# Two banks at a time on VectorE: exponentials of a full attention shared between two engines

## The chip, the cores and the metric

The kernel runs on one core of a Trainium2 chip. The metric is the device time of one execution in microseconds; the median of three runs stands for a kernel. The profile is that of one execution, with times from the start of its span.

## What is computed

A layer of a transformer on 2048 tokens of width 128, in float32: a causal attention of 16 heads with a head width of 8, in which query, key and value are the normalised input itself; a mixture of 8 experts, of which each token takes two; a full attention with projections; a second pass through the same experts. Each is added to its input, and each takes the layer norm of it.

```python
x = x + attn_a(layernorm(x))      # causal, q = k = v = layernorm(x)
x = x + ffn(layernorm(x))         # 8 experts, top 2
x = x + attn_b(layernorm(x))      # full: softmax(q k^T / sqrt(8)) v, then w_proj and bias
x = x + ffn(layernorm(x))
```

The change touches the full attention, `attn_b`: 16 heads x 2048 x 2048 scores, an exponential of each, a sum weighted by them over the values, and the quotient.

## The kernel before

The engines' programs are written out by hand in one block per engine, with semaphores between them. Every engine takes its own instructions in order. `n = 0` is the causal attention and `n = 1` the full one; both use the same functions.

**Tiling.** The 2048 queries are cut into four blocks of 512 (`BLK`), the 16 heads into four groups of four. A block with a group is a segment (`SEGS`), numbered q, so there are 16, with four groups per block. In the full attention a segment goes through 16 tiles of 128 keys. A segment with a key tile is a step (`STEPS[1]`, 256 of them, numbered st), with t the key tile within its segment. In each step the four heads are handled as two pairs (`pr` 0 and 1), and a score pair has the number idx = 2 st + pr.

**A step.** TensorE computes the scores of a pair into two banks of PSUM, 512 columns for each head (`scores`, L1376). ScalarE takes the exponential of both banks in one instruction of 1024 columns and writes it to a ring in SBUF (`attention_exps`, L769). TensorE multiplies it with the values (`values`, L1408) and sums over the steps of a segment in bank 6 or 7; the trace lists each of these float32 products as two records, eight a step. Three slots of two banks hold scores (`SLOTS`): the scores of idx go into slot idx % 3 and so wait until idx - 3 has been read (L1361 to L1364).

**Sharing.** The list `vector_steps` names the steps in which VectorE helps: nine in the causal attention and 69 in the full one. There ScalarE computes only the first head of the second pair, 512 columns, and VectorE the second head, by eight passes (`exp_pass`, k = 0 to 7): it takes the scores out of PSUM, scaled and clamped (L996, after which the bank is free), rounds to a power of two (L1002), takes the fraction (L1005), builds the power by a shift of integers (L1008), and evaluates a polynomial (L1012 to L1030), the last pass writing to the ring. Four buffers in `temps` hold what lies between. `PASS_AT` says how many rounds after st - 2 each pass stands in VectorE's program.

**The order.** TensorE's program goes in rounds p (L1444 to L1452): scores of the first pair of step p + 2, values of the first pair of step p, values of the second pair of step p - `late`, scores of the second pair of step p + 2. `LATE` is 3 in the full attention, so that VectorE has time; it falls to 0 at the end. VectorE's program goes through the same rounds (L1033 to L1067): in each come first what belongs to ends of segments, then the router's work, then the passes of `exp_pass`.

**Ends of segments and blocks.** When a segment's sum is done, VectorE copies it out of PSUM (`evict`, L943), TensorE transposes it (`turn`, L1416), and VectorE divides by the sums (`normalise`, L949 and L960). After the fourth group of a block TensorE transposes the block (`turn_attention`, L1423) and multiplies it with the projection (`project`, L1430), VectorE adds it to x (L970) and takes the layer norm; TensorE transposes again (L1279) and computes the router's logits (`route`, L1437), and VectorE chooses the experts (`router`, `slots` at L1123 to L1131, `token_weights` at L1106 to L1114), with the ranks from TensorE in between (`rank_products`). `TOP_AT`, `WEIGHTS_AT` and `SECOND_AT` are the rounds or steps of these. GpSimd (POOL) adds the bias to x and sends rows on to the experts.

## Time and profile before

| | |
|---|---|
| Median of three runs | 1077.91 us (1077.34 to 1078.38) |
| The profiled execution | 1080.84 us |
| Its span, first to last instruction | 1078.6 us |
| Full attention, first exponential to the end of the last | 476.87 to 926.31 us |

The profile's page gives, per engine, the busy time and its share of the span. The full attention is a little over two fifths of the span, and it is the only stage whose work the change moves, so the rows below were taken from that stretch for the most part. PE is TensorE's matmuls and PEld its weight loads, DVE is VectorE, ACT is ScalarE. An instruction's recorded time runs from its start to its last write: on ACT, PE and DVE the next one often starts before that, so the distance between two starts, and not the duration, is what one costs its engine.

### The profile page before, as it was taken

The numbers are of one execution on the slowest core, as the hardware profiler recorded it, in microseconds if no ns is written. First come the engines' busy times: TensorE is split into PE (matmuls) and PEld (weight loads), VectorE is DVE, ScalarE is ACT, GpSimd is POOL, SyncE is SP. The second block draws the span as 40 slices with busy tenths as digits, with TensorE's granted clock in tenths as the row PEclk, the third lists the DMA queues.
The fourth block names the chain that finished last, engine by engine and source line by source line (L and its number), as shares of the span: only waits on it lengthen the run. The fifth ranks groups of instructions, "written<-read, shape, count | busy, mean of one in ns | idle before, by whom it ended". The sixth has DMA issues, their size and how long they took to land.

```text
span 1078.6 us, 20234 instructions
## 1 busy us (share of the span) xinstructions
PE 933.5 (87%) x7039; PEld 383.5 (36%) x7039; DVE 692.5 (64%) x1845; ACT 818.2 (76%) x1028; POOL 262.7 (24%) x366
## 2 busy tenths in 40 slices
PE   2999999999719998669999999999999999629992
PEld 1222222222219997322222222222222222229992
DVE  7263523565535665478998778877887788336654
ACT  2899999999604454179999999999999999315541
POOL 1432451133234555000100012000300040035552
PEclk9999999999959999789999999999999999859996
DMA  7979721643201111379000000000000031101114
GB/s 197 228 218 284 220 74 50 221 131 89 75 29 45 50 55 47 103 238 166 9 9 8 10 11 26 9 2 1 22 1 2 1 99 40 39 31 49 55 50 136
DMA packets 77210, 84.33 MB, mean 78 GB/s; under 512 B 7583, under 2 KB 65288, under 8 KB 77064
## 3 DMA queue, kind: packets, MB, share of 16 engines
q1 hardware_dynamic: 65240, 59.03, 19.7%
q0 software_dynamic: 10848, 23.23, 7.2%
q8 instruction: 50, 0.82, 0.3%
q10 hardware_dynamic: 1040, 0.98, 0.3%
q14 instruction: 32, 0.26, 0.1%
HBM read 38.72 MB, written 44.30 MB: 77 GB/s over the span
## 4 chain that ended last, share of the span: by engine, by line
PE 63%; DVE 12%; ACT 12%; issue 5%; DMA 5%; POOL 2%; SPq 0%; ACTq 0%; DVEq 0%; POOLq 0%
PE ps L1408 25%; PE ps L1376 18%; ACT ring L769 11%; PE ps L1520 5%; PE ps L1511 3%; PE ps L1512 3%; PE ps L1513 3%; DMA choice_rows<-ring,row_out 2%; POOL slot_rows L634 1%; PE ps L1416 1%; PE ps L1501 1%; DMA ring<-slot_rows,row_in 1%; PE ps L1290 1%; DVE temps L996 1%; PE ps L1437 1%
## 5 line engine op out<-in xcount | busy, mean ns | idle before, releaser
L769 ACT ACTIVATE ring<-ps 128x1024 f32<-128x1024 f32 (+3 forms) x832 | 696.8, 1047 | 24.0 <-PE ps L1376 23.4
L1408 PE MATMUL ps<-ring,vs 128*32 128x512 f32 (+3 forms) x3328 | 438.4, 583 | 0.0
L1376 PE MATMUL ps<-qa,ka 51*128 51x512 bf16 (+4 forms) x1664 | 284.6, 376 | 26.9 <-ACT ring L769 8.5
L1376 PEld LDWEIGHTS ps<-qa,ka 51*128 51x128 bf16 (+1 forms) x1664 | 72.6, 93 | 424.1 <-ACT ring L769 396.0
L782 ACT ACTIVATE ring<-ps 128x256 f32<-128x256 f32 (+1 forms) x114 | 52.0, 456 | 121.3 <-PE ps L1513 117.5
L1408 PEld LDWEIGHTS ps<-ring,vs 128*32 128x32 f32 x3328 | 69.7, 108 | 118.1 <-issue 102.3
L996 DVE TENSOR_SCALAR temps<-ps 128x512 f32<-128x512 f32 x78 | 53.5, 686 | 71.8 <-PE ps L1376 71.7
L550 POOL TENSOR_SCALAR_AFFINE_SELECT ring<-ring 128x256 f32<-128x256 f32 x128 | 51.7, 410 | 177.2 <-ACT ring L769 175.6
L1511 PE MATMUL ps<-zgT,w_lower 128*128 128x256 f32 x304 | 90.7, 298 | 2.1 <-DVE zgT L1182 2.1
L673 POOL DMA_INDIRECT choice_rows<-ring,row_out x76 | 74.3, 978 | 73.8 <-DVE ring L1216 61.9
L1512 PE MATMUL ps<-zgT,upper 128*128 128x256 f32 x304 | 87.2, 287 | 0.0
L1513 PE MATMUL ps<-zgT,upper 128*128 128x256 f32 x304 | 86.5, 284 | 0.0
L1520 PE MATMUL ps<-wd,ring 128*128 128x128 f32 x608 | 75.0, 276 | 1.7 <-DVE ring L1204 1.7
L1520 PEld LDWEIGHTS ps<-wd,ring 128*128 128x128 f32 x608 | 70.8, 192 | 2.5 <-DVE ring L1204 2.4
L1204 DVE TENSOR_TENSOR ring<-ring,ps 128x256 f32<-128x256 f32 (+1 forms) x114 | 56.0, 507 | 23.5 <-ACT ring L782 22.1
L634 POOL DMA_INDIRECT slot_rows<-zx,slot_row x32 | 33.8, 1056 | 145.5 <-DVE z_second L1114 137.7
L943 DVE COPY out_room<-ps 128x512 f32<-128x512 f32 x32 | 22.0, 687 | 64.0 <-PE ps L1408 64.0
L1511 PEld LDWEIGHTS ps<-zgT,w_lower 128*128 128x128 f32 x304 | 58.9, 194 | 2.9 <-issue 2.9
L1030 DVE SCALAR_TENSOR_TENSOR ring<-temps 128x512 f32<-128x512 f32 x78 | 54.0, 692 | 8.2
L1512 PEld LDWEIGHTS ps<-zgT,upper 128*128 128x128 f32 x304 | 59.1, 195 | 0.0
L1513 PEld LDWEIGHTS ps<-zgT,upper 128*128 128x128 f32 x304 | 58.8, 193 | 0.0
L782 ACT ACT_TABLE_LOAD x38 | 48.8, 1283 | 10.0 <-DVE bounds L1144 9.3
(173 smaller groups left out, 853.7 us busy)
## 6 DMA issues: line engine op xcount, KB each, us to landing
slot_rows<-pad_rows SPq DMA_DIRECT2D x6, 2730.0 KB, 20.8
upper<-upper_weights POOLq DMA_DIRECT2D x16, 512.0 KB, 4.9
qa<-score_rows SPq DMA_DIRECT2D x62, 96.0 KB
ka<-score_rows SPq DMA_DIRECT2D x16, 288.0 KB, 5.7
upper_weights<-temps SPq DMA_DIRECT2D x16, 256.0 KB, 2.0
ring<-choice_rows SPq DMA_DIRECT2D x16, 256.0 KB, 4.9
score_rows<-zT SPq DMA_DIRECT2D x7, 384.0 KB, 3.3
score_rows<-ring SPq DMA_DIRECT2D x6, 384.0 KB, 3.0
```

The lines of the kernel that those rows point to most:

```text
L673: pool.indirect_dma_start(choice_dram[n], bass.IndirectOffsetOnAxis(ap=row_out[:, j:j + 1], axis=0), y[:, j, :], None).then_inc(s["sc"], 16)
L769: act.activation(probs[pr][:, st % depth, 0:heads, 0:w], ps[:, 2 * slot:2 * slot + heads, 0:w], ACT.Exp, scale=SCALE).then_inc(s["ex"], 1)
L782: act.activation(sg[:, fs, :], ps[:, fs, 0:UNIT], ACT.Silu).then_inc(s["sl"], 1)
L996: dve.tensor_scalar(a, ps[:, 2 * ((2 * st + 1) % SLOTS) + 1, :], SCALE * LOG2E, EXP_LOW, ALU.mult, ALU.max).then_inc(s["cl"], 1)
L1030: dve.scalar_tensor_tensor(out=probs[1][:, st % RING1, 1, :], in0=y, scalar=EXP_B, in1=a, op0=ALU.add, op1=ALU.mult).then_inc(s["dx"], 1)
L1204: dve.tensor_tensor(hT[:, fs, :], sg[:, fs, :], ps[:, fs, UNIT:2 * UNIT], ALU.mult).then_inc(s["h"], 1)
L1376: ins = pe.matmul(ps[:, 2 * slot + jj, 0:w], ka[rows, i, pr, P * t:P * (t + 1)], qa[rows, q % Q_RING, pr, BLK - w:BLK], start=True, stop=True)
L1408: ins = pe.matmul(ps[32 * h:32 * (h + 1), 6 + q % 2, BLK - w:BLK], vs[:, t, c0:c0 + 32], probs[pr][:, st % (RING0, RING1)[pr], j, 0:w], st ...
L1511: pe.matmul(dst, w_lower[:, e, c, fs], zgT[:, 0, :], start=True, stop=False)
L1512: pe.matmul(dst, upper[:, e, c, fs], zgT[:, 1, :], start=False, stop=False)
L1513: ins = pe.matmul(dst, upper[:, e, c, fs], zgT[:, 0, :], start=False, stop=True)
L1520: ins = pe.matmul(ps[:, 5, D * j:D * (j + 1)], hT[:, f, P * j:P * (j + 1)], wd[:, e, f, :], start=f == 0 and j == 0, stop=f == FCH - 1, sk ...
```

## The change

In the full attention (`n = 1`) a shared step's second pair is now VectorE's altogether: every pass of `exp_pass` works on both banks of the pair, 1024 columns, and ScalarE leaves that exponential out (`continue` in `attention_exps`). In detail:

- The shared steps of the full attention become 36 instead of 69, at key tiles that depend on the group; in blocks after the first these are tiles 2 and 12 in the first group, 4 and 10 in the second, 1, 7 and 13 in the third, 3 and 9 in the fourth. They lie at least six steps apart. The causal attention keeps its nine.
- The passes are spread over five rounds (`PASS_AT[1]`) and the values of the second pair come four rounds late instead of three (`LATE`), so that what follows the end of a segment moves by one round, `TOP_AT` with it.
- The intermediate results need buffers of 1024 columns. Two pairs come from `temps`, and the third from the room behind `zT`. For this `zT` is used in the full attention as two turning blocks of 512 columns, and holds the normalised sums, their transposes and the router's transposes of a block in turn; `out_room` becomes the end of the same tensor. The power of two (pass 3) is written to the ring itself, so the wait for a free ring slot moves from pass 7 to pass 3.
- Since ScalarE signals fewer exponentials, everyone who waits for its count asks `scalar_exps(idx)`, which leaves the shared ones out.

```diff
-LATE = (0, 3)
+LATE = (3, 4)
-TOP_AT = ((32, 57, 106), (78, 142, 206))
+TOP_AT = ((32, 57, 106), (79, 143, 207))
-PASS_AT = (0, 0, 0, 1, 1, 1, 2, 2)
+PASS_AT = ((0, 0, 0, 1, 1, 1, 2, 2), (0, 0, 1, 1, 2, 3, 3, 4))
 def vector_steps(n):
-        if t in ((2, 5, 13) if i == 0 and b > 0 else (2, 5, 11, 14) if i == 1 and b > 0 else (2, 5, 8, 11, 14)):
+        if t in (((3, 9, 15), (5, 11), (1, 7, 13), (3, 9)) if b == 0 else ((2, 12), (4, 10), (1, 7, 13), (3, 9)))[i]:
             chosen.append(st)
+def scalar_exps(idx):
+    return idx - sum(2 * st + 1 < idx for st in SHARED[1])
 def late(n, st):
-    return min(LATE[n] if n else max(0, min(LATE[1], since // 2)), (left + 1) // 2)
+    return min(LATE[n] if n else max(0, min(LATE[0], since // 2)), (left + 1) // 2)
...
-        zT = sb("zT", [P, N_TOK])
-        att = zT[:, :].rearrange("p (t d) -> p t d", d=D)
+        turned = sb("turned", [P, N_TOK + 3 * BLK])
+        zT = turned[:, 0:N_TOK]
...
-        out_room = sb("out_room", [P, 3 * BLK])
-        o_sb = out_room[:, 0:2 * BLK].rearrange("p (r n) -> p r n", n=BLK)
-        attT = out_room[:, 2 * BLK:3 * BLK]
+        out_room = turned[:, N_TOK:N_TOK + 3 * BLK]
+        o_sb = out_room[:, BLK:3 * BLK].rearrange("p (r n) -> p r n", n=BLK)
+        pairs = [turned[:, 2 * BLK:4 * BLK], temps[:, 0:2, :].rearrange("p r n -> p (r n)"),
+                 temps[:, 2:4, :].rearrange("p r n -> p (r n)")]
+        def turned_at(b):
+            return slice(BLK * (b % 2), BLK * (b % 2 + 1))
...
-                    pool.wait_ge(attn[1]["ex"], 20 + 24 * b)
+                    pool.wait_ge(attn[1]["ex"], scalar_exps(20 + 24 * b))
...
+                        if n == 1 and pr == 1 and st in SHARED[1]:
+                            continue
                         heads = 1 if pr == 1 and st in SHARED[n] else 2
...
                 def exp_pass(st, k):
                     m = shared_no(n, st)
-                    a, y, f, v = (temps[:, u, :] for u in ((0, 1, 2, 3), (2, 1, 0, 3))[m % 2])
+                    out_ = probs[1][:, st % RING1, 1, :]
+                    if n:
+                        out_ = probs[1][:, st % RING1, :, :].rearrange("p r n -> p (r n)")
+                        a, y, f = (pairs[u] for u in ((0, 1, 2), (2, 1, 0))[m % 2])
+                        v = out_
+                    else:
+                        a, y, f, v = (temps[:, u, :] for u in ((0, 1, 2, 3), (2, 1, 0, 3))[m % 2])
...
-                        dve.tensor_scalar(a, ps[:, 2 * ((2 * st + 1) % SLOTS) + 1, :], SCALE * LOG2E, EXP_LOW,
+                        bank = 2 * ((2 * st + 1) % SLOTS)
+                        from_ = ps[:, bank:bank + 2, :].rearrange("p r n -> p (r n)") if n else ps[:, bank + 1, :]
+                        dve.tensor_scalar(a, from_, SCALE * LOG2E, EXP_LOW,
                                           ALU.mult, ALU.max).then_inc(s["cl"], 1)
...
                     elif k == 3:
+                        if n == 1 and st < RING1:
+                            for g in range(2 if st < 5 else 3):
+                                for side in range(2):
+                                    dve.wait_ge(rows_w[side][g], 2 * 3 * 16)
+                        if n == 1 and st >= RING1:
+                            dve.wait_ge(s["v1"], st - RING1 + 1)
...
-                        dve.scalar_tensor_tensor(out=probs[1][:, st % RING1, 1, :], in0=y, scalar=EXP_B, in1=a,
+                        dve.scalar_tensor_tensor(out=out_, in0=y, scalar=EXP_B, in1=a,
                                                  op0=ALU.add, op1=ALU.mult).then_inc(s["dx"], 1)
...
-                            if st - 2 + PASS_AT[k] == p:
+                            if st - 2 + PASS_AT[n][k] == p:
...
-                        pe.wait_ge(s["ex"], idx - SLOTS + 1)
+                        pe.wait_ge(s["ex"], scalar_exps(idx - SLOTS + 1) if n else idx - SLOTS + 1)
...
-                        pe.wait_ge(s["ex"], 2 * st + pr + 1)
+                        if n == 0 or pr == 0 or st not in SHARED[1]:
+                            pe.wait_ge(s["ex"], scalar_exps(2 * st + pr + 1) if n else 2 * st + pr + 1)
```

## Rows read from the trace of the kernel before

**Rows 1.** Page, busy time of each engine, share of the span, instructions

```profile
PE 933.5 (87%) x7039; PEld 383.5 (36%) x7039; DVE 692.5 (64%) x1845; ACT 818.2 (76%) x1028; POOL 262.7 (24%) x366
```

**Rows 2.** Busy time by stretch: stretch, length, engines, granted clock, DMA share, GB/s

```profile
476.87:926.31 449.44, 438.45 (x3214) 101.65 (x3214) 366.93 (x754) 443.26 (x515) 41.08 (x39) 0.99 0.12 30
```

**Rows 3.** Chain that ended last, whole run: start, us, what

```profile
561.06 1.24 ACT ring L769
562.87 1.26 ACT ring L769
567.87 1.34 ACT ring L769
```

**Rows 4.** Groups by form, 476 to 923: busy us, mean ns, idle before

```profile
L769 ACT ACTIVATE ring<-ps 128x1024 f32<-128x1024 f32 x440 | 425.4, 1164 | 6.2 <-PE ps L1376 6.2
...
L1002 DVE TENSOR_SCALAR temps<-temps 128x512 f32<-128x512 f32 x69 | 30.5, 442 | 7.7 <-DVE temps L996 0.5
```

**Rows 5.** Timeline, ACT, 598 to 608: start, us, what, idle before

```profile
597.39 4.16 ACT L769 ACTIVATE ring<-ps 128x1024 f32<-128x1024 f32 x4
601.85 1.02 ACT L769 ACTIVATE ring<-ps 128x1024 f32<-128x1024 f32 x1 [0.29 <-PE ps L1376]
603.17 1.02 ACT L769 ACTIVATE ring<-ps 128x1024 f32<-128x1024 f32 x1 [0.29 <-PE ps L1376]
604.58 1.02 ACT L769 ACTIVATE ring<-ps 128x1024 f32<-128x1024 f32 x1 [0.39 <-PE ps L1376]
605.89 2.85 ACT L769 ACTIVATE ring<-ps 128x1024 f32<-128x1024 f32 x3 [0.29 <-PE ps L1376]
```

**Rows 6.** Timeline, PE, 600.9 to 606, at a block end

```profile
600.77 0.66 PE L1423 MATMUL ps<-ident,zT 128*128 128x128 f32 x4 [0.34 <-DVE zT L960]
601.36 0.39 PE L1376 MATMUL ps<-qa,ka 51*128 51x512 bf16 x2
...
602.67 0.39 PE L1376 MATMUL ps<-qa,ka 51*128 51x512 bf16 x2
...
604.09 0.39 PE L1376 MATMUL ps<-qa,ka 51*128 51x512 bf16 x2
```

**Rows 7.** Timeline, PE, 654.4 to 660.3, around a turn (L1416)

```profile
655.89 0.39 PE L1376 MATMUL ps<-qa,ka 51*128 51x512 bf16 x2
...
656.80 0.39 PE L1376 MATMUL ps<-qa,ka 51*128 51x512 bf16 x2
...
658.11 0.61 PE L1376 MATMUL ps<-qa,ka 51*128 51x512 bf16 x4
```

**Rows 8.** Chain, 648 to 657.5, between ACT's end and PE's scores

```profile
649.45 0.05 issue
```

**Rows 9.** Timeline, weight loads of PE, 648.5 to 653

```profile
649.49 0.10 PEld L1376 LDWEIGHTS ps<-qa,ka 51*128 51x128 bf16 x2 [0.42 <-ACT ring L769]
...
650.81 0.18 PEld L1376 LDWEIGHTS ps<-qa,ka 51*128 51x128 bf16 x4 [0.84 <-ACT ring L769]
```

**Rows 10.** Timeline, DVE, 649.3 to 655: first and last pass, eviction, next chain

```profile
649.41 0.69 DVE L996 TENSOR_SCALAR temps<-ps 128x512 f32<-128x512 f32 x1 [1.66 <-PE ps L1376]
...
653.64 0.69 DVE L1030 SCALAR_TENSOR_TENSOR ring<-temps 128x512 f32<-128x512 f32 x1
654.25 0.68 DVE L943 COPY out_room<-ps 128x512 f32<-128x512 f32 x1
654.85 0.68 DVE L996 TENSOR_SCALAR temps<-ps 128x512 f32<-128x512 f32 x1
```

**Rows 11.** Groups, whole span: an operation of 256 columns

```profile
L1182 DVE TENSOR_TENSOR zgT<-ps,zgT 128x256 fp32r<-128x256 f32 x40 | 17.0, 424 | 1.4
```

**Rows 12.** Timeline, DVE, 630 to 643: normalise's first, slots' first and last

```profile
630.65 0.25 DVE L949 RECIPROCAL rsum<-ps 128x16 f32<-128x16 f32 x1
...
634.22 0.19 DVE L1123 TENSOR_TENSOR left<-ps,base 128x32 f32<-128x32 f32 x1 [1.51 <-PE ps L1487]
...
635.10 0.15 DVE L1131 TENSOR_TENSOR base<-base,ps 128x8 f32<-128x8 f32 x1
```

More of the change, by code:

```diff
@@ L935, in attention_vector @@
                 s, NS = attn[n], len(STEPS[n])
-                dst = (x if n == 0 else att)[:, :, :].rearrange("p t (g j d) -> p t g j d", g=GROUPS, j=HG)
+                dst = (x[:, :, :] if n == 0 else zT[:, 0:2 * BLK].rearrange("p (t d) -> p t d", d=D)).rearrange(
+                    "p t (g j d) -> p t g j d", g=GROUPS, j=HG)
                 def evict(q):
@@ L959, in normalise @@
                     else:
-                        dve.tensor_tensor(dst[:, ts, i, :, :], o[:, :, :, 0:HD], r, ALU.mult).then_inc(s["on"], 1)
+                        at = slice(TPB * (b % 2), TPB * (b % 2 + 1))
+                        dve.tensor_tensor(dst[:, at, i, :, :], o[:, :, :, 0:HD], r, ALU.mult).then_inc(s["on"], 1)
                 def copy_attention(b):
                     dve.wait_ge(s_attT, b + 1)
-                    dve.tensor_copy(attT[:, :], ps[:, 7, :]).then_inc(s_attTc, 1)
+                    dve.tensor_copy(zT[:, turned_at(b)], ps[:, 7, :]).then_inc(s_attTc, 1)
                 def add_projection(b):
@@ L978, in copy_turned @@
                     dve.wait_ge(s_tp[2 * n + 1], b + 1)
-                    dve.tensor_copy(zT[:, BLK * b:BLK * (b + 1)], ps[:, 7, :]).then_inc(s_zT[2 * n + 1], 1)
+                    cols = turned_at(b) if n else slice(BLK * b, BLK * (b + 1))
+                    dve.tensor_copy(zT[:, cols], ps[:, 7, :]).then_inc(s_zT[2 * n + 1], 1)
                 def copy_logits(b):
@@ L1022, in exp_pass @@
                     else:
-                        if n == 1 and st < RING1:
-                            for g in range(2 if st < 5 else 3):
-                                for side in range(2):
-                                    dve.wait_ge(rows_w[side][g], 2 * 3 * 16)
-                        if st >= RING1:
+                        if n == 0:
                             dve.wait_ge(s["v1"], st - RING1 + 1)
                         dve.wait_ge(s["ch"], chain_ + 6)
-                        dve.scalar_tensor_tensor(out=probs[1][:, st % RING1, 1, :], in0=y, scalar=EXP_B, in1=a,
+                        dve.scalar_tensor_tensor(out=out_, in0=y, scalar=EXP_B, in1=a,
                                                  op0=ALU.add, op1=ALU.mult).then_inc(s["dx"], 1)
@@ L1422, in turn_attention @@
                     for j in range(TPB):
-                        ins = pe.transpose(ps[:, 7, P * j:P * (j + 1)], att[:, TPB * b + j, :], ident[:, :])
+                        at = TPB * (b % 2) + j
+                        ins = pe.transpose(ps[:, 7, P * j:P * (j + 1)], zT[:, P * at:P * (at + 1)], ident[:, :])
                     ins.then_inc(s_attT, 1)
@@ L1429, in project @@
                         dst = ps[:, 7, D * j:D * (j + 1)]
-                        ins = pe.matmul(dst, attT[:, P * j:P * (j + 1)], wproj[:, :], start=True, stop=True)
+                        at = TPB * (b % 2) + j
+                        ins = pe.matmul(dst, zT[:, P * at:P * (at + 1)], wproj[:, :], start=True, stop=True)
                     ins.then_inc(s_pj, 1)
@@ L1436, in route @@
                     for t in range(TPB * b, TPB * (b + 1)):
-                        ins = pe.matmul(ps[:, 7, EXPERTS * (t % TPB):EXPERTS * (t % TPB + 1)], zT[:, P * t:P * (t + 1)],
+                        at = TPB * (b % 2) + t % TPB if n else t
+                        ins = pe.matmul(ps[:, 7, EXPERTS * (t % TPB):EXPERTS * (t % TPB + 1)], zT[:, P * at:P * (at + 1)],
                                         rwT[:, :], start=True, stop=True)
```

## The prediction

> **What bounds the kernel now.** I read the page first: ScalarE (ACT), from which the change takes work, is busy for 76% of the span, TensorE (PE) for 87%, VectorE (DVE) for 64% [rows 1], a mean over stages that have little in common. So next the stretch of the second, full attention alone, from its first exponential to the end of its last: 449.4 us, with ACT busy for 443.3, PE for 438.5, DVE for 366.9 of it, at a granted clock of 0.99, so at the upper of its two levels (2.4 GHz) [rows 2]. There ACT and PE are almost level, so the next question is what each of them needs at the least.
>
> ACT: in the chain of the whole run two full exponentials (1024 columns) start 1.81 us apart (561.06 to 562.87), so one takes 0.905 us of ACT; a period of three steps with one half exponential takes 5.00 (562.87 to 567.87), so the half costs 5.00 - 5 x 0.905 = 0.475 [rows 3]. The recorded duration of a full one is longer (mean 1.164, [rows 4]) since ACT starts the next before the last is written; this D creeps up by about 0.0125 each (1.24 to 1.34 over eight, [rows 3]) and falls back to 1.02 when ACT has to wait [rows 5]. Floor of ACT now: 443 full x 0.905 + 69 half x 0.475 = 400.9 + 32.8 = 433.7. So 15.7 of the 449.4 us is ACT waiting. They stand at the ends of segments: a turn ahead of time-critical scores costs 0.41 (worked out below), eleven times, 4.5; a block end 2.2 in one run of steps (4.46 - 4 x 0.905, then 0.41, 0.50 and 0.41 [rows 5]) and about 1.0 in the rounds of the router's and rank products behind it, three times, 9.6; what is left, 1.6, is the start.
>
> Beside the starts that lie 1.32, 1.41 and 1.31 apart instead of 0.905 stands PE with turn_attention (itself held 0.34 by DVE) and project between the scores [rows 6]. PE's own round of four scores and eight value records takes 1.54 (656.80 to 658.11, and 0.61 - 0.38 = 0.23 on to the next pair, without a wait) [rows 7] against 1.81 for two exponentials: it has 0.27 to spare in a full step. What PE does besides, ACT sees only when that and the lead are used up.
>
> **The change, part by part.** Everything else in the program keeps its order: the first attention has the same nine shared steps, passes and lateness (LATE[0] is now the 3 that LATE[1] was), and the sum below is for the stage of 449.4 us alone.
>
> *Work taken from ACT.* 36 steps instead of 69 are shared, but in each ACT leaves out a whole exponential: 476 x 0.905 = 430.8, that is 2.9 less than 433.7. This is all that the change can give at ACT's pace; anything more must come out of the 15.7 of waits.
>
> *The slot.* There are three slots of two banks. Now VectorE holds one whole slot, and ACT, which skips it, comes to the next two score pairs 0.475 us sooner than before. Call the shared step s. The scores of the first pair of s+1 go into the slot that ACT's exponential of the second pair of s-1 frees. From its end: 0.05 to PE's start [rows 8], 1.32 from that score pair to the next one, which stands behind eight value records [rows 9], 0.39 for the scores and 0.10 to ACT (601.36 + 0.39, then 601.85) [rows 5, 6]: 1.86, plus D before it. ACT has by then only three exponentials between, 3 x 0.905 = 2.715. It waits D + 1.86 - 2.715: 0.17 at D = 1.02, 0.27 when D has crept to 1.12 after eight. Before, the half exponential lay in between (3.19), and there was no wait until D = 1.33. Bounds per step: 0.17, and 0.49 at the 1.34 of [rows 3]; since each wait sets D back I take 0.24: 36 x 0.24 = 8.6, new.
>
> *VectorE's chain.* Eight passes of 512 columns take 4.92 now (649.41 to the end of the one at 653.64) [rows 10]. A pass of the same kind at 256 columns takes 0.424 [rows 11] against 0.69: 1.04 ns a column, 0.53 for 512 more. Six passes grow by that, to 1.22. The two immediate ones with one SBUF source take 0.44 [rows 4] and run at about twice that pace; no row shows them wider. Bounds: nothing more, or 0.53 more; I take half the slope, 0.27, as the row itself is that much shorter. 4.92 + 6 x 0.53 + 2 x 0.27 = 8.64 us (8.1 to 9.2). The Trainium skill, VectorE: DVE Perf Modes, in its section on the TRN2 errata, has (N + 151)/0.96 ns for an fp32 operation of two tensors; the row of 0.69 agrees (0.691 by the formula), and by it an estimate for 1024 columns is 1.22, which leaves the sum as it is. Work of VectorE in all: 36 x 8.64 = 311 against 69 x 4.92 = 339, but in longer pieces.
>
> Who waits for the chain? The values of s, now four rounds late. From the scores of s to its values lie six steps less the end of a round: 11 x 0.905 + 0.24 = 10.2, less 0.39 for the scores and 0.5 for the half of the values that follows (of the 1.32 between two pairs), 9.3; 0.15 go for the two waits (0.05 and 0.10 as above). So 0.5 is left over 8.64, and 0.27 of PE's spare time before it matters. Evicting a segment (0.60, 654.25 to 654.85 [rows 10]) inside the chain is thus covered. Where evict and normalise (a reciprocal of 0.25 [rows 12] and a product of as much, 0.49) both lie inside, in the second group of each block, 1.09 - 0.77 = 0.32 is late, four times: 1.3. The chain at 90 (154, 218) has slots (1.0, 634.22 to the end of the one at 635.10 [rows 12]) and the token weights (five operations of that size, 0.6) in it, and as its next shared step is seven away the lead of ACT covers 0.57 more: 1.6 - 1.07 = 0.53, three times: 1.6. Together 2.9 (0 to 8).
> The first pass now holds the slot for 1.22 instead of 0.69. PE comes back for it 0.23 after the wait above, some 1.6 after the scores are there; covered unless VectorE is late by over 0.3, and a period leaves it 10.2 - 8.64 = 1.5 free.
>
> *Segment and block ends.* A turn costs PE 0.91 - 0.23 = 0.68 [rows 7], where 0.23 is the distance of two score pairs from above. Before, it fell ahead of the tight scores behind a shared step: 0.68 - 0.27 = 0.41 each. Now it falls where ACT has a lead, except in the third group of a block (shared at 1, 7, 13), where it comes just ahead of the tight pair: 0.68 - 0.27 = 0.41, four times, 1.6. At a block end no shared step lies between 2 and 12 any more: DVE is free and the 0.34 goes. Turn 0.68, turn_attention as much, project 1.42 - 0.23 = 1.19 [rows 6], less 3 x 0.27, less a lead of 0.67 (four exponentials, 3.62, less D = 1.10 and 1.85): 1.07. The router's products (eight records as project's, 1.09) two rounds after the shared step at 12, less 2 x 0.27: 0.55. Rank products (no row is nearer than the turn's 0.68) ahead of the tight pair: 0.41. 2.03 a block, 6.1. The start stays PE's; with the first shared step one later I take 1.5.
>
> *Nothing for:* the four rounds of lateness (one more slot of seven in use), the ring's wait moved to the fourth pass (values of s-7 are done one round before PE writes the scores of s), the bias additions of POOL, which count the fewer exponentials (their results are wanted tens of us later), and zT, cut to two turning blocks: reused two blocks later. SP's queue waits on scores as before; no DMA is moved. If one of these had no cover, it would show as a wait of ACT of about one step, 1.8.
>
> *Sum:* 430.8 + 8.6 + 2.9 + 1.6 + 6.1 + 1.5 = 451.5, against 449.4: +2.1. The profiled execution took 1080.84 with a span of 1078.6, and the median of the three runs is 1077.91; the difference goes on the median: **1080.0**. The gain of 2.9 and the 3.6 that the old waits lose (15.7 to 12.1) go into the new 8.6 at the shared steps.
>
> **Rivals.** *The lead suffices (faster).* If D stays at 1.02 (0.17 a step, 6.1), nothing is late on VectorE, and the block ends cost the 1.1 of PE alone: 430.8 + 6.1 + 1.6 + 3.3 + 1.5 = 443.3, 6.1 less than 449.4: 1071.8. For it: all the work removed from the tight rounds is real. Against: D creeps without exception between waits [rows 3].
> *The chain is too long (slower).* At 9.2, with the two immediate passes at the full price, the cover falls from 0.77 to 0.25. Plain chains still fit, but each with an evict (0.60) or a normalise (0.49) in it now makes the values of s late, and PE with them, and ACT at the tight pair right behind: eleven such by 0.3 (3.3), four by a further 0.5 (2.0), three by a further 0.5 (1.5): +6.8 over the forecast, 1086.7. It decides from a chain of about 8.9. For it: the chain before already ran without a pause into the next one (653.64, 654.25, 654.85 [rows 10]). Against: both passes read and write flat columns as they did.
>
> **How the numbers follow.** Forecast 0.65 (its own range 1077 to 1083), faster rival 0.20, slower rival 0.15. What a measurement of this kernel can tell from no change is about 0.2%, 2.2 us: 1075.8 to 1080.1. Of the forecast's 0.65 I put 0.34 inside that, 0.28 above, 0.03 below; the faster rival gives 0.18 faster and 0.02 same, the slower one 0.15 slower. Faster 0.21, same 0.36, slower 0.43. The range reaches to most of both rivals: 1073 to 1086.
>
> **What would show it.** Exponentials of the second attention: 476, all of 1024 columns. Behind each shared step one start of about 1.15 instead of 0.905, 36 times. Passes of 1.22 and 0.71; a chain of 8.6. The ends of the eleven segments without their 0.41. A stage of about 451. Wrong if ACT starts at 0.905 straight through the shared steps (then 1072), if the two immediate passes are near 0.97, or if PE is seen waiting for the last pass in plain stretches.

## The result, and the profile after

The changed kernel takes **1087.65 us** (median of four runs, 1087.14 to 1088.31), the one before 1077.62 in the same comparison (1076.68 to 1078.38): ratio 1.0085, interval 1.0068 to 1.0101. It is 0.85% slower; the forecast was 1080.0 with a range of 1073 to 1086. In after the exponentials are L780, the scores L1400, the values L1433, the eight passes L1018, L1024, L1027, L1036, L1040, L1044, L1048 and L1054, POOL's bias addition L701.

Page of after, busy times, which answers to [rows 1]:

```profile
PE 941.2 (87%) x7039; PEld 384.2 (35%) x7039; DVE 677.3 (62%) x1581; ACT 819.1 (75%) x992; POOL 261.3 (24%) x366
```

The second attention of after from the first exponential to the end of the last, as [rows 2]:

```profile
473.50:933.15 459.65, 448.46 (x3214) 103.11 (x3214) 350.74 (x489) 444.29 (x479) 40.74 (x39) 0.99 0.12 30
```

The stage went from 449.44 to 459.65 us: **+10.2**, at the same granted clock of 0.99. That is about the difference of the medians (+9.7 against the three runs ahead of the prediction, +10.0 here). The part ahead of the stage varies between profiles of kernels that are alike up to there (the stage begins at 473.50 here, at 476.87 in [rows 2]), so stages are compared below.

Groups by form in that stretch of after, as [rows 4]:

```profile
L780 ACT ACTIVATE ring<-ps 128x1024 f32<-128x1024 f32 x476 | 444.3, 1070 | 16.1 <-PE ps L1400 14.9
...
L1018 DVE TENSOR_SCALAR temps<-ps 128x1024 f32<-128x1024 f32 x18 | 22.0, 1224 | 44.1 <-PE ps L1400 44.1
...
L1054 DVE SCALAR_TENSOR_TENSOR ring<-temps,turned 128x1024 f32<-128x1024 f32 x18 | 22.0, 1223 | 0.5
...
L1024 DVE TENSOR_SCALAR temps<-turned 128x1024 f32<-128x1024 f32 x18 | 15.7, 874 | 1.9
L1024 DVE TENSOR_SCALAR temps<-temps 128x1024 f32<-128x1024 f32 x18 | 12.8, 711 | 1.9
```

All 476 exponentials are there, 36 skipped. Their pace is 0.904, so the floor is 430.3, and ACT waits for 29.2 us in distances of starts, where it had waited for 15.9. (The floor is what ACT would need if each exponential started 0.904 after the one before.) Two places hold most of it. First, the second pair behind a shared step. Timeline of after, ACT, behind step 115, from two windows; a line merges exponentials that follow each other, so the first line ends with the second exponential and the second line with the third:

```profile
680.36 2.04 ACT L780 ACTIVATE ring<-ps 128x1024 f32<-128x1024 f32 x2
...
680.36 3.10 ACT L780 ACTIVATE ring<-ps 128x1024 f32<-128x1024 f32 x3
```

The second exponential starts at 681.26 by its record; the third ends at 683.46 and lasts 1.02, so it starts at 682.43: 1.17 after the second instead of 0.904, a wait of 0.27. This is the tight pair: a wait of this kind stands behind every one of the 36 shared steps, 0.18 to 0.68 us (median 0.34, as late values and turns add to some), 11.6 in sum. Second, values that wait for VectorE. Waits of after in the stage (us in total, times, longest), and below them the chain of the stretch from 682 to 705:

```profile
ACT ring L780 <- PE ps L1400: 14.9, 43, 0.7
PEld ps L1433 <- DVE ring L1054: 8.8, 14, 1.1
```

```profile
687.96 0.99 PE ps L1433 x8
...
689.49 1.31 PE ps L1433 x8
...
699.72 1.09 PE ps L1433 x8
...
701.64 0.99 PE ps L1433 x8
```

Eight value records take 0.99 when nothing holds them (687.96, 701.64), 1.31 at 689.49, where the chain of step 115 has an eviction in it, and 1.09 at 699.72, where the chain of step 121 is a plain one of 8.55. In the records the late pair's first product starts 0.014 behind the first pair's; behind 23 of the 36 shared steps it starts later than that, by 0.1 (five) up to 1.28, 12.1 us in sum. It then starts 0.05 to 0.06 after the last pass ends.

The third thing was not looked for. Timeline of after, around a bias addition of POOL in the first block, to the values of the same step:

```profile
512.44 1.27 POOL L701 TENSOR_TENSOR x<-x,bias 128x512 f32<-128x512 f32 x1 [19.55 <-ACT ring L780]
...
512.79 1.48 DVE L1024 TENSOR_SCALAR temps<-turned 128x1024 f32<-128x1024 f32 x1
...
520.53 1.23 DVE L1054 SCALAR_TENSOR_TENSOR ring<-temps,turned 128x1024 f32<-128x1024 f32 x1
...
520.55 1.05 PE L1433 MATMUL ps<-ring,vs 128*32 128x512 f32 x4
...
521.81 1.05 PE L1433 MATMUL ps<-ring,vs 128*32 128x512 f32 x4 [0.21 <-DVE ring L1054]
```

The pass of 0.69 takes 1.48 while POOL adds the bias. The chain, which has an eviction and a normalisation in it as well, runs to 10.30, and the two pairs of values, 520.55 and 521.81, run one after the other, 2.24 instead of 0.99 to the next scores. All four bias additions lie on this second pass (1.33, 1.48, 1.49 and 1.58), which is why its mean above is 874.

The kernel before has such collisions too. Timeline of before, POOL and DVE:

```profile
495.83 1.31 POOL L692 TENSOR_TENSOR x<-x,bias 128x512 f32<-128x512 f32 x1 [64.01 <-ACT ring L769]
...
495.91 1.78 DVE L1020 SCALAR_TENSOR_TENSOR temps<-temps 128x512 f32<-128x512 f32 x1
```

The seventh pass takes 1.78 there instead of 0.69. Yet behind none of the 69 shared steps of before does the late pair start later than the first. So the collision is not new in after; that there is no room for it is.

### The profile page after: what moved, and what is told of

Its sections match the earlier page's. It is cut to its first block, busy times and chain, and to the rows that moved or that the text cites. A ratio compares the mean times of both kernels' runs of the same rounds, so it can differ in the third digit from the quotient of the medians.

```text
span 1084.9 us, 19707 instructions
## 1 busy us (share of the span) xinstructions
PE 941.2 (87%) x7039; PEld 384.2 (35%) x7039; DVE 677.3 (62%) x1581; ACT 819.1 (75%) x992; POOL 261.3 (24%) x366
## 4 chain that ended last, share of the span: by engine, by line
PE 63%; DVE 12%; ACT 11%; issue 6%; DMA 5%; POOL 2%; SPq 0%; ACTq 0%; POOLq 0%; DVEq 0%
PE ps L1433 26%; PE ps L1400 17%; ACT ring L780 10%; PE ps L1548 5%; PE ps L1539 3%; PE ps L1540 3%; PE ps L1541 3%; DMA choice_rows<-ring,row_out 2%; PE ps L1441 1%; POOL slot_rows L643 1%; DMA ring<-slot_rows,row_in 1%; PE ps L1529 1%; PE ps L1314 1%; PE ps L1465 1%; DVE zx L853 1%
## 5 line engine op out<-in xcount | busy, mean ns | idle before, releaser
L780 ACT ACTIVATE ring<-ps 128x1024 f32<-128x1024 f32 (+3 forms) x796 | 697.7, 1024 | 32.6 <-PE ps L1400 30.9
L1433 PE MATMUL ps<-ring,vs 128*32 128x512 f32 (+3 forms) x3328 | 450.0, 583 | 0.5 <-DVE ring L1054 0.5
L1400 PE MATMUL ps<-qa,ka 51*128 51x512 bf16 (+4 forms) x1664 | 282.8, 375 | 27.4 <-ACT ring L780 8.3
L1400 PEld LDWEIGHTS ps<-qa,ka 51*128 51x128 bf16 (+1 forms) x1664 | 71.0, 93 | 421.4 <-ACT ring L780 383.7
L1433 PEld LDWEIGHTS ps<-ring,vs 128*32 128x32 f32 x3328 | 72.8, 108 | 130.3 <-issue 93.3
L1539 PE MATMUL ps<-zgT,w_lower 128*128 128x256 f32 x304 | 90.5, 298 | 2.1 <-DVE zgT L1206 2.1
L1018 DVE TENSOR_SCALAR temps<-ps 128x1024 f32<-128x1024 f32 (+1 forms) x27 | 28.2, 1045 | 72.4 <-PE ps L1400 72.3
L955 DVE COPY turned<-ps 128x512 f32<-128x512 f32 x32 | 22.0, 686 | 68.4 <-PE ps L1433 68.4
L1539 PEld LDWEIGHTS ps<-zgT,w_lower 128*128 128x128 f32 x304 | 58.7, 193 | 2.9 <-issue 2.9
L630 POOL COPY z_second<-zx 128x512 f32<-128x512 f32 x6 | 3.7, 610 | 190.8 <-DVE zx L853 190.3
```

The costliest lines, as they stand in the source:

```text
L780: act.activation(probs[pr][:, st % depth, 0:heads, 0:w], ps[:, 2 * slot:2 * slot + heads, 0:w], ACT.Exp, scale=SCALE).then_inc(s["ex"], 1)
L1400: ins = pe.matmul(ps[:, 2 * slot + jj, 0:w], ka[rows, i, pr, P * t:P * (t + 1)], qa[rows, q % Q_RING, pr, BLK - w:BLK], start=True, stop=True)
L1433: ins = pe.matmul(ps[32 * h:32 * (h + 1), 6 + q % 2, BLK - w:BLK], vs[:, t, c0:c0 + 32], probs[pr][:, st % (RING0, RING1)[pr], j, 0:w], st ...
L1539: pe.matmul(dst, w_lower[:, e, c, fs], zgT[:, 0, :], start=True, stop=False)
```

## The experiments

**Theory:** the loss is the tight pair (about 10) and values late behind VectorE's chain (more than the 2.9 forecast). **Rivals:** the tight pair alone; the block ends; that skipping an exponential does nothing because TensorE sets the pace. The table has the stage and ACT's waits in it, by distances of starts above 0.904 (0.477 for 512 columns), and the ratio to the kernel before on the same chip.

| kernel | stage | ACT's waits | median | ratio (95%) |
|---|---|---|---|---|
| before | 449.4 | 15.9 | 1077.6 | 1 |
| after | 459.7 | 29.2 | 1087.7 | 1.0085 (1.0068 to 1.0101) |
| chain_512 | 452.1 | 21.7 | 1081.5 | 1.0034 (1.0018 to 1.0049) |
| half_exp_back | 463.9 | 14.7 | 1093.2 | 1.0144 (1.0118 to 1.0169) |
| half_36 | 460.1 | 12.5 | 1090.0 | 1.0101 (1.0070 to 1.0132) |
| bias_later | 461.3 | 30.8 | 1090.9 | 1.0109 (1.0092 to 1.0126) |
| bias_one_column | 457.7 | 27.3 | 1099.1 | 1.0188 (1.0164 to 1.0211) |
| order_wide | 683.7 | 253.2 | 1314.5 | 1.2180 (1.2159 to 1.2200) |
| order_tight | 465.5 | 35.0 | 1097.3 | 1.0165 (1.0140 to 1.0190) |
| wide_late5 | 461.6 | 31.2 | 1091.2 | 1.0114 (1.0083 to 1.0145) |
| wide_late5_t13 | 459.5 | 29.0 | 1090.1 | 1.0109 (1.0089 to 1.0128) |
| wide_late5_t2 | 452.6 | 19.5 | 1081.7 | 1.0030 (1.0018 to 1.0042) |
| tight_late5 | 470.1 | 37.0 | 1099.7 | 1.0190 (1.0173 to 1.0206) |
| half_late4 | 449.2 | 15.7 | 1077.5 | 0.9988 (0.9972 to 1.0003) |
| half_late4_t13 | 448.0 | 13.2 | 1078.1 | 1.0003 (0.9989 to 1.0018) |

### A shorter chain

```diff
                 def exp_pass(st, k):
+                    if n and k:
+                        a, y, f, v, out_ = (u[:, 0:BLK] for u in (a, y, f, v, out_))
```

The second head of every shared pair is left out in passes 1 to 7.

> The changed kernel, but passes 1 to 7 of a shared step work on the first bank alone, so that the second head's columns are left uncomputed; the first pass still reads both banks. The chain falls from 8.55 to about 5.2 us and can never be late. Lead theory: the 0.28 at each shared step stays (36 of them, 10 us), only what was late on VectorE goes, about 4 us: 1083 to 1085. Chain theory: all of the 10 us that the change costs go: 1077 or less.

The stage is 7.6 shorter than after's; the time lies between the two expectations. The waits at the first pair behind a shared step fall from 6.5 to 2.1, and those of steps 96, 160 and 224 (1.7) are gone; those at the second pair stay at 10.2. So lateness of the chain costs about 7.5 and the tight pair about 10. The window of its stage:

```profile
473.97:926.06 452.09, 439.79 (x3214) 100.17 (x3214) 237.98 (x490) 443.24 (x479) 37.56 (x39) 0.99 0.12 30
```

TensorE has the same 3214 records as in before and in after. Its busy time, which had grown from 438.45 to 448.46, is back at 439.79, and no late pair is left. So the amount of TensorE's work does not set the length of after's stage. (The run also halves most of VectorE's work; wide_late5_t2 below leaves it whole.)

### ScalarE's work put back, and the old sharing at the new steps

```diff
+                            act.activation(scrap[:, :], wd[:, 0, :, :].rearrange("p c d -> p (c d)"), ACT.Exp,
+                                           scale=SCALE).then_inc(s["ex"], 1)
                             continue
```

> The changed kernel with one more instruction in each of the 36 shared steps: where ScalarE leaves the exponential out, it computes one of 512 columns from constant weights into a scrap buffer, which nobody reads. That adds 36 x 0.477 = 17.2 us to ScalarE's own work. Lead theory (the time is lost because ScalarE comes to the next two score pairs 0.9 us early, before TensorE could have them): the dummy fills time in which ScalarE waits anyway, the 18 us of waits at these two pairs nearly go, and the time stays within 3 us of the changed kernel (1085 to 1090). Chain theory (the time is lost because VectorE's eight wide passes are late): the dummy is real work on the bounding engine, some of the chain's lateness is hidden, 1098 to 1105.

Timeline of half_exp_back, ACT (L779 is the added exponential, L784 the usual):

```profile
682.69 0.86 ACT L779 ACTIVATE scrap<-wd 128x512 bf16<-128x512 f32 x1
683.21 10.43 ACT L784 ACTIVATE ring<-ps 128x1024 f32<-128x1024 f32 x11
```

The added one costs ACT 0.52, 36 times: 18.7. The stage grew by only 4.2. So 14.5 us of after's waits vanish as soon as ACT has half an exponential more between a shared step and the second pair behind it: those at the second pair fall from 11.6 to 3.4, those at the first from 6.5 to 0.5. The run takes most of both away at once, so it does not tell them apart. The time lies between the two expectations, nearer to that of the tight pair.

half_36 is the other side of the same question: the code of before (eight passes of 512, ACT's half exponential kept) at after's 36 steps, with `LATE = (3, 4)` and after's `TOP_AT`.

> The kernel before with the changed kernel's 36 steps and four rounds of lateness, but sharing only one bank, as before: ScalarE computes 476 full and 36 half exponentials, 447.5 us of its own work against 430.3 in the changed kernel. Lead theory: the half exponential keeps ScalarE behind TensorE, no wait at the shared steps (10 to 18 us gone) and nothing late on VectorE: a stage of 456 to 458, so in spite of 17 us more work no slower than the changed kernel, 1084 to 1087. If the waits behind shared steps come from the steps' places and not from the skipped exponential, they stay and the stage is 470 or more, 1097.

Groups by form of half_36 in its stage:

```profile
L769 ACT ACTIVATE ring<-ps 128x1024 f32<-128x1024 f32 x476 | 451.2, 1275 | 3.7 <-PE ps L1376 3.3
...
L769 ACT ACTIVATE ring<-ps 128x512 f32<-128x512 f32 x36 | 31.4, 871 | 0.8 <-PE ps L1376 0.8
```

ACT does 36 x 0.477 = 17.2 us more than in after, and the stage is 460.1 against 459.7. That was over the expectation's 456 to 458: half_36 has the half exponential and a short chain, after has neither, and the two come out half a microsecond apart: what the change frees on ACT goes into waits. Against before, half_36 gives ACT 14 us more to do (33 halves more), and the wide sharing does not earn them back: what it takes from ACT comes back as waits.

### POOL's bias addition

bias_later lets POOL start six exponentials later:

```diff
-                    pool.wait_ge(attn[1]["ex"], scalar_exps(20 + 24 * b))
+                    pool.wait_ge(attn[1]["ex"], scalar_exps(26 + 24 * b))
```

> The changed kernel with GpSimd's four bias additions released six exponentials later. In the changed kernel each of the four (1.28 us) lies on VectorE's second pass of a shared step, which then takes 1.33 to 1.58 us instead of 0.69. If the two engines hold each other up there, the second pass falls to 0.69 in these four steps and the waits that follow in steps 15, 27, 39, 51 and 57 go, about 2 us: 1085.5. If the long passes have another cause they stay: 1087.6.

Timeline of bias_later, DVE and POOL:

```profile
500.86 1.22 DVE L1048 SCALAR_TENSOR_TENSOR turned<-turned,ring 128x1024 f32<-128x1024 f32 x1
...
501.31 1.92 POOL L701 TENSOR_TENSOR x<-x,bias 128x512 f32<-128x512 f32 x1 [69.93 <-ACT ring L780]
...
502.12 2.19 DVE L1054 SCALAR_TENSOR_TENSOR ring<-temps,turned 128x1024 f32<-128x1024 f32 x1
```

The second pass is back at 0.69, but now the addition meets the last ones: it takes 1.92 instead of 1.27, and the last pass 2.19 instead of 1.22. The chains stay long (9.52, 10.60, 9.52 and 9.52), and the stage is no shorter. The collision was only moved, and the time of 1090.9 lies above both expectations.

bias_one_column adds the bias to one of the 128 columns and leaves out the rest.

```diff
-                    pool.tensor_tensor(x[:, ts, :], x[:, ts, :],
+                    pool.tensor_tensor(x[:, ts, 0:1], x[:, ts, 0:1],
```

> The changed kernel with GpSimd's bias addition on one of 128 columns only; the rest of the bias is left out. Theory (a long operation of GpSimd holds up the pass of VectorE that it lies on, so that the chains at steps 9, 21, 33 and 45 are 0.6 to 0.9 us longer): the second pass is back at 0.69 there, chains 8.6 to 9.7, waits behind these four steps mostly gone, stage 1.5 to 3 us shorter than 459.65, time 1084.5 to 1086.5. Rival (these chains are late by evict and normalise alone, or the waits there come from elsewhere): second pass 1.3 or more as before or waits unchanged, time 1087 to 1088.

Timeline of bias_one_column, DVE and POOL:

```profile
494.19 1.22 DVE L1018 TENSOR_SCALAR turned<-ps 128x1024 f32<-128x1024 f32 x1 [1.47 <-PE ps L1400]
...
495.03 0.20 POOL L701 TENSOR_TENSOR x<-x,bias 128x4 f32<-128x4 f32 x1 [63.74 <-ACT ring L780]
...
495.52 0.69 DVE L1024 TENSOR_SCALAR temps<-turned 128x1024 f32<-128x1024 f32 x1
```

The pass is 0.69 again and the stage 2.0 shorter, within the expected 1.5 to 3: that is the price of the four collisions. The time of the whole missed the expectation by 13 us for a reason outside the stage: x without most of its bias goes to other experts, and the second expert pass has 160 products of L1539 instead of 144. Only its stage can be compared.

### The order on TensorE

order_wide puts the scores of the second pair ahead of the late values in every round (the block `for st in late_at(n, p): values(st, 1)` moves behind `scores(p + LAG, 1)`).

> The changed kernel with TensorE's round in another order in the full attention: the scores of the second pair come ahead of the late values instead of behind them, so that four value records and not eight stand between the two score pairs of a round (0.5 us less). Lead theory: ScalarE waits for D + 1.36 against 2.715, so not at all; the 11.6 us at the second pair behind a shared step go and part of the 6.5 at the first: 1073 to 1078. Chain theory: the values of a shared step come 0.23 us later, which covers little: 1085 to 1087.

Timeline of order_wide, PE and ACT:

```profile
640.58 0.39 PE L1400 MATMUL ps<-qa,ka 51*128 51x512 bf16 x2
...
640.90 1.05 PE L1433 MATMUL ps<-ring,vs 128*32 128x512 f32 x4
641.07 1.02 ACT L780 ACTIVATE ring<-ps 128x1024 f32<-128x1024 f32 x1 [0.28 <-PE ps L1400]
...
641.88 0.39 PE L1400 MATMUL ps<-qa,ka 51*128 51x512 bf16 x2
...
642.20 1.05 PE L1433 MATMUL ps<-ring,vs 128*32 128x512 f32 x4
```

Both expectations missed by over 200 us. Four value records of one pair take 0.98 (640.90 to 641.88), as long as eight of both pairs when these follow each other directly. The two pairs go to different output partitions (32 h in `values`) and run side by side; apart, they cost twice. A round grew from 1.54 to 2.61.

order_tight therefore keeps the eight together, and moves both score pairs ahead of them only in the round behind a shared step:

```diff
                         scores(p + LAG, 0)
+                    tight = n == 1 and p + LAG < NS and p + 1 in SHARED[1]
+                    if tight:
+                        scores(p + LAG, 1)
...
-                    if p + LAG < NS:
+                    if p + LAG < NS and not tight:
                         scores(p + LAG, 1)
```

> The changed kernel, but in the round behind each shared step both score pairs stand ahead of both value pairs in TensorE's program (in the other rounds nothing moves, and the eight value records stay together). Theory (the 36 waits of 0.28 to 0.41, 11.6 us in sum, are the second score pair standing behind eight value records while ACT has only three exponentials to go): they fall under 3 us; some comes back as values waiting for VectorE, which gets 0.28 less per period; stage 449 to 453, time 1077 to 1081. Rival (TensorE now idles some 0.5 between the two score pairs and has too little to spare, so that the same time is lost at the pairs behind): stage 457 to 460, time 1085 to 1088.

Chain of order_tight, from 682 on:

```profile
685.65 2.01 ACT ring L780 x2
687.66 0.05 issue
687.71 0.39 PE ps L1400 x2
688.10 0.99 PE ps L1433 x8
689.10 0.32 PE ps L1400 x2
```

The rival held, and more: TensorE stands still until an exponential frees a slot (687.66), its values come later, and the waits move one step on: 14.1 us at the second pair of s+2 (36 times) and 6.9 at its first. So this order does not save the tight pair: TensorE waits for the slot instead, and ACT waits a step later.

### More lateness for the values

```diff
-LATE = (3, 4)
-TOP_AT = ((32, 57, 106), (79, 143, 207))
+LATE = (3, 5)
+TOP_AT = ((32, 57, 106), (80, 144, 208))
```

> The changed kernel with the values of the second pair five rounds late instead of four (and TOP_AT one round on): every wide chain gets 1.8 us more before TensorE needs it, and the whole result is computed. If the 7.6 us by which the stage shrank with the short chain are VectorE's lateness, they go here too: a stage of about 452 us and 1080 to 1081.5, with the 0.28 behind each shared step unchanged (10 us). If the short chain gained by something else (less traffic of VectorE, say), the time stays near 1087.6.

The waits at the first pair behind a shared step fell from 6.5 to 0.5, yet the stage grew to 461.6, and the time of 1091.2 lies above both expectations. Timeline of wide_late5 at a block end:

```profile
609.38 1.11 DVE L853 TENSOR_SCALAR zx<-x,mv,rstd 128x128 f32<-128x128 f32 x4
...
610.41 1.21 DVE L1018 TENSOR_SCALAR turned<-ps 128x1024 f32<-128x1024 f32 x1
...
611.77 0.39 PE L1400 MATMUL ps<-qa,ka 51*128 51x512 bf16 x2 [1.95 <-DVE turned L1018]
...
612.26 1.02 ACT L780 ACTIVATE ring<-ps 128x1024 f32<-128x1024 f32 x1 [1.31 <-PE ps L1400]
```

The layer norm, one round later, stands in front of the pass that frees the slot of step 76. In wide_late5_t13 this step is at key tile 13 instead of 12:

> The wide version with the values of a shared pair one round later still (LATE 5, TOP_AT one later), and the first group of the later blocks shared at key tile 13 instead of 12, so that the layer norm's round, which moves on by one, no longer meets the first pass. The theory (about 7.5 us of the changed kernel's stage is the values waiting for VectorE's chain, and one round more covers it): the waits at the first pair behind a shared step stay under 1 us as with LATE 5 alone, the 9.6 us of extra waits at rounds 77 to 82 go, stage 451.5 to 453, time 1079 to 1081. The rival (what LATE 5 lost in those rounds belongs to the later end of the segment itself, not to the layer norm beside the first pass): the waits stay there, stage 459 to 462, time 1087 to 1091.

The rival held, by another hold-up. Timeline of wide_late5_t13:

```profile
618.62 1.23 DVE L1054 SCALAR_TENSOR_TENSOR ring<-temps,turned 128x1024 f32<-128x1024 f32 x1
...
620.00 1.20 PE L1433 MATMUL ps<-ring,vs 128*32 128x512 f32 x8 [1.15 <-DVE logits L997]
...
621.85 1.94 ACT L780 ACTIVATE ring<-ps 128x1024 f32<-128x1024 f32 x2 [1.87 <-PE ps L1400]
```

Now the copy of the router's logits, which frees bank 7 for the next segment's values, stands behind the passes. wide_late5_t2 leaves that shared step out (`(2,)` in the first group of the later blocks, 33 shared steps):

> The wide version with LATE 5 (TOP_AT one later) in TensorE's unchanged order, and the first group of the later blocks shared at key tile 2 only: 33 shared steps, ACT's floor 479 x 0.904 = 433.0, 2.7 more than with 36. Theory (values waiting for a late chain are some 7 us of the changed kernel's 459.65, and the extra loss with LATE 5 was the second shared step of the first group beside a block's end): waits at first pairs under 1 us, at second pairs 33 x 0.28 = 9.2, block ends 2 each or less, stage 449.5 to 452, that is 8 to 10 under the changed kernel in spite of 2.7 more of exponentials; time 1077.5 to 1080. Rival (LATE 5 moves work that costs as much wherever it lands, and the chain is not the cause): stage 457 or more, time 1085 or more.

The window of its stage:

```profile
475.82:928.46 452.64, 440.51 (x3214) 101.08 (x3214) 328.39 (x466) 445.20 (x482) 40.85 (x39) 0.99 0.12 30
```

The stage is 7.0 shorter than after's although ACT has 2.7 more to do: 9.7 us of waits are gone, first pairs at 1.1, second pairs still at 9.1 (33 x 0.28). No wait of L1433 for L1054 is left. Of the 9.7, 3.0 lie at the three block ends (steps 73 to 84: 1.43 instead of 2.44 each), where this run has a shared step less; the other 6.7 are close to the 7.5 of chain_512. The whole computation is done here, so the lateness of the values is shown to be the larger surprise. The stage lies 0.6 and the time 1.7 above what was expected, and the kernel is still 0.3% slower than before. tight_late5 joins it with the order of order_tight:

> The same order, with LATE 5 (TOP_AT one later), and the first group of the later blocks shared at key tile 2 only, so that no pass lies beside a block's end; ACT takes three exponentials more, 479 x 0.904 = 433.0. Theory (two causes make up the loss of the changed kernel: the tight pair, and values waiting for a late chain, 7.5; here both are gone): 6.5 of waits at first pairs and 11.6 at second pairs fall to under 3 together, the waits of a block end stay at about 2 each, stage 442 to 447, time 1070 to 1075, faster than both kernels. Rival (the waits move to other pairs as TensorE has no time to spare): stage 452 or more, time 1080 or more.

It missed. Timeline of tight_late5, ACT:

```profile
689.42 2.86 ACT L780 ACTIVATE ring<-ps 128x1024 f32<-128x1024 f32 x3 [0.61 <-PE ps L1433]
```

With LATE 5 the ring in SBUF is full when the scores go ahead of the values that would free it: 32 waits of that kind, 26.8 us. So this run says nothing on the two causes together.

### A better kernel before

half_late4 is the kernel before with `LATE = (3, 4)` and `TOP_AT` one later; half_late4_t13 also shares (2, 13) instead of (2, 5, 13) in the first group.

> The kernel before with the values of the second pair four rounds late instead of three (TOP_AT one round on), its 69 half-shared steps untouched. One part of the change alone. The transposes at the end of a segment come a round later, three rounds behind a shared step instead of two, where TensorE has 0.27 more in hand: the 0.42 at eleven segment ends shrinks to 0.15 or less, up to 3 us: 1074 to 1077. If lateness by itself costs something (a ring slot more in use), 1078 or more.

> The kernel before with LATE 4 (TOP_AT one later) and the first group of the later blocks shared at key tiles 2 and 13 instead of 2, 5 and 13: one half exponential fewer per block on VectorE, so that its passes are out of the way of a block's end. Theory (the block ends with LATE 4 were longer because the passes of tile 5 stood in front of the layer norm): waits of ACT at rounds 72 to 82 fall by about 1.5 us a block while ACT does 3 x 0.43 = 1.3 more, stage 445 to 447.5, time 1074 to 1076. Rival (the ends are TensorE's own work): stage 450 to 451.5, time 1078 to 1080.

Neither differs from before in its time. half_late4 lies between its two expectations, half_late4_t13 has the time of its rival and a stage between the two. The waits fell to 13.2 in the second, but three half exponentials went back to ACT; the stage of 448.0 is 0.5 above the expected end, a gain of 1.4 too small for the median to show.

## Why the prediction was wrong, point by point

- *Work taken from ACT:* 476 x 0.905 = 430.8; measured 476 x 0.904 = 430.3. Right.
- *The passes and the chain:* 1.22 and 0.71, 8.64 in all; measured 1.22 and 0.69, 8.55 in a plain chain. Right; the fp32 formula of the Trainium skill, VectorE: DVE Perf Modes, section on the TRN2 errata, had given 1.22, and the rows of 1.218 to 1.224 agree.
- *The slot:* a wait behind each shared step, 36 x 0.24 = 8.6; measured 0.18 to 0.68 at all 36, 10.2 in sum where no chain is late (chain_512; a mean of 0.28) and 11.6 in after. The mechanism was right and its size low by 1.6. half_36 and half_exp_back show the same: where half an exponential lies in between, the waits at these pairs fall to 3.1 and 3.4.
- *"Who waits for the chain?"* is **the step that failed**. It put the cover at 0.5 over a chain of 8.64 and at 0.77 with PE's spare time, and the lateness at "together 2.9 (0 to 8)". Measured: 7.5 (chain_512), and 6.7 away from the block ends in wide_late5_t2. The number in it that was wrong is "0.5 for the half of the values that follows". One pair alone takes 0.98, as order_wide shows; the late pair costs nothing only if it starts with the other. Measured from the late start, PE needs 0.98, so 0.48 less is left: a cover of 0.02 instead of 0.5. The trace of after agrees: at the 23 late pairs the chain less the lateness, which is the room that the chain had, comes to 8.3 to 9.0, where the forecast had 9.15 (9.3 less 0.15), and five of the plain chains were 0.1 late. So PE did wait for the last pass, one of the signs that the prediction named for being wrong. What PE can give back, 0.27 a step, was right: of the 12.1 us by which late pairs start, 6.8 lie above 0.27 each, close to the 7.5 of chain_512.
- *"Nothing for: ... the bias additions of POOL"* failed too, by 2.0 of these 7.5 (bias_one_column). The reason given, that nobody waits for their results, is true and beside the point: they hold up VectorE. The Trainium skill, SBUF — State Buffer, section on SBUF's two separate sides, speaks of a pair of ports that VectorE and GpSimd share, held by the one that starts first for its whole instruction, where VectorE's has two inputs in SBUF or runs in a mode that takes both ports. The rows agree to 0.15: POOL's addition ends at 513.71 and a pass of 0.69 behind it would end at 514.40 (512.79 + 1.48 = 514.27); in bias_later the addition waits for L1048 (ends 502.08, + 1.27 = 503.35, measured 503.23), and L1054 for it (503.23 + 1.22 = 504.45, measured 504.31). The prediction did not weigh it, though the trace of before has the same collision (L1020 at 495.91), where no value waited for it.
- *Segment and block ends:* third-group turns 0.41 each; about 0.39 (in chain_512, where no late chain lies beside it: 0.26 at the first pair of step 104 and 0.13 more than elsewhere at its second). Block ends 2.03 each; 2.2 to 2.4. The start 1.5; 1.5. Right within 1.5 us in all.
- *The sum:* 451.5 against 459.65. Floor 430.3, tight pairs 10.2, turns 1.6, block ends 7.2, start and end 1.5 make 450.8, so about 9 are left. chain_512 shows 7.5 of them to be lateness, where the forecast had 2.9; what the rest is stays open.
- *The rivals:* "the chain is too long" gave 1086.7 and described the place rightly, but not the cause: it decided from a chain of 8.9, and the chain is 8.55. It is the cover that was short, so its coming within 1 us of the result is luck. "The lead suffices" reckoned 0.17 behind each shared step and nothing late; the mean was 0.28 (chain_512), and 23 pairs were late.

Not settled: why five plain chains are 0.1 late where the corrected count leaves 0.02 over; and no run had the tight pair and the late values both removed with the whole computation done.

## What to carry to other kernels

An engine that hands over a whole buffer of a ring of three loses the lead that it needs for the next two: count the exponentials (or whatever it does) between the freeing of a buffer and the need for it. A shorter piece of work left there took most of the wait away (half_exp_back, half_36), but neither run was faster for it, as the piece itself costs time. When work moves to an engine in longer pieces, the cover of what waits for it must be reckoned with all that may lie between the pieces, other engines' instructions that hold it up included. Before a size is halved because two things share a stretch of time, look whether they run one after the other or side by side.

## What was not expected of the hardware

- **Two pairs of value products cost no more than one.** Eight fp32 records of two pairs, to four groups of 32 output partitions, take 0.99 if issued in a row; four of one pair alone take 0.98 (order_wide), and a pair that is late by some time lengthens the stretch by that time (1.31 at 689.49, 2.24 at 520.55). The Trainium skill, TensorEngine Tiling (Array Packing), section on key properties, says that different tiles of the array can work in parallel; these rows agree.
- **POOL and VectorE hold each other up** where their instructions overlap: 0.69 became 1.33 to 1.58, 1.22 became 2.19, and POOL's 1.27 became 1.92. The first pass, which reads PSUM, was not held: it took 1.22 from 511.46 on, though POOL's addition began in it at 512.44 and took its usual 1.27.
